# A fill of 320 columns on GpSimd ahead of each of 32 gathers, in a recommender tower on eight cores

### Which function is being tuned?

```
e = stack([tbl_0[ids[:, 0]], ..., tbl_31[ids[:, 31]]], axis=1)   # 1024 x 32 x 64
idx_i, idx_j = triu_indices(32, k=1)                              # 496 pairs
left = einsum('bpd,pde->bpe', e[:, idx_i], W)                     # W: 496 x 64 x 64
z = sum(left * e[:, idx_j], axis=-1)                              # 1024 x 496
h = concatenate([z, dense_ctx], axis=1)
h = maximum(h @ W_top1 + b_top1, 0)                               # 512 -> 512
h = maximum(h @ W_top2 + b_top2, 0)                               # 512 -> 256
y = h @ W_top3                                                    # 256 -> 1
```

### What was edited?

GpSimd writes zeros to 320 columns of a new scratch tile before it issues each gather. Each gather has a strip of its own, nothing reads the tile, and no semaphore is involved.

```diff
+PAUSE = 320
 ...
+        pause = sb("pause", [PART, FIELDS, PAUSE])
 ...
             for f in reversed(range(FIELDS)):
+                nc.gpsimd.memset(pause[:, f, :], 0.0)
                 nc.gpsimd.indirect_dma_start(
                     rows[:, f, :], None, tables[f][:, :],
                     bass.IndirectOffsetOnAxis(ap=ids_sb[:, f:f + 1], axis=0),
                 ).then_inc(fields_in[f // 2], 16)
```

### What does the profiler show before the change?

How to read it: one execution, slowest core, us unless ns; L and a number is a source line. 1 busy time by engine, 2 the same in 40 slices (tenths; PEclk the granted TensorE clock), 3 DMA queues, 4 the chain that set the end, 5 groups by cost and what they waited for, 6 DMA issues and landing times.

```text
span 111.1 us, 1226 instructions; the slowest of 8 cores (88.2 to 111.1 us)
## 1 busy us (share of the span) xinstructions
PE 64.2 (58%) x248; PEld 32.0 (29%) x248; DVE 53.5 (48%) x77; ACT 60.6 (54%) x459; POOL 43.4 (39%) x54
## 2 busy tenths in 40 slices
PE   0000156763000880059999988578877998880892
PEld 0000022111000420032495342123216263470791
DVE  0000013400023000099654899999999999992002
ACT  0400012160000072277657999799999999999410
POOL 2777777777677773000000000007555464410000
PEclk9999999999999999999999999999999669999769
DMA  1399999999999511000000000000000000000000
GB/s 20 78 296 303 333 307 317 339 342 331 323 302 348 188 33 24 0 0 0 0 0 6 0 0 3 0 0 6 0 3 0 0 0 0 0 3 6 0 0 0
DMA packets 4794, 10.86 MB, mean 98 GB/s; under 512 B 1713, under 2 KB 2354, under 8 KB 4786
## 3 DMA queue, kind: packets, MB, share of 16 engines
q1 hardware_dynamic: 2930, 9.72, 26.6%
q0 software_dynamic: 1024, 1.05, 3.9%
q10 hardware_dynamic: 832, 0.01, 0.4%
HBM read 10.78 MB, written 0.00 MB: 97 GB/s over the span
## 4 chain that ended last, share of the span: by engine, by line
ACT 30%; another core or an unknown queue 21%; issue 20%; PE 18%; DVE 9%; ACTq 0%
ACT prod L390 28%; PE left L289 12%; DVE prod L334 8%; PE left L307 3%; PE left L267 1%; DVE z L347 1%; PE turned L247 1%; PE turned L315 1%; ACT x_stat L381 1%; ACT zT L377 1%; ACT h2T L410 0%; PE turned L259 0%; DVE y_sb L362 0%; ACTq L409 0%
## 5 line engine op out<-in xcount | busy, mean ns | idle before, releaser
L289 PE MATMUL left<-w,x_stat 64*128 64x512 f32 (+4 forms) x174 | 47.6, 634 | 23.6 <-issue 12.7
L334 DVE TENSOR_TENSOR prod<-left,rows 128x1024 f32<-128x1024 f32 (+3 forms) x36 | 37.1, 1039 | 46.3 <-remote 23.5
L390 ACT ACTIVATE prod<-prod 128x64 f32<-128x64 f32 x216 | 51.9, 245 | 5.0 <-issue 3.4
L390 ACT ACTIVATION_READ_ACCUMULATOR prod<-prod 128x1 f32 x216 | 41.2, 191 | 2.0 <-issue 2.0
L224 POOL DMA_INDIRECT rows<-in_tbl,ids_sb x32 | 30.3, 948 | 11.0 <-issue 8.5
L289 PEld LDWEIGHTS left<-w,x_stat 64*128 64x128 f32 x174 | 20.9, 241 | 41.6 <-issue 22.4
L233 POOL TENSOR_TENSOR prod<-prod 128x320 f32<-128x320 f32 (+2 forms) x16 | 12.4, 778 | 42.4 <-DVE prod L334 42.4
L381 ACT COPY x_stat<-turned 128x128 f32<-128x128 f32 x16 | 4.1, 258 | 34.6 <-PE turned L247 18.2
L347 DVE TENSOR_REDUCE z<-prod 128x10 f32<-128x320 f32 (+5 forms) x36 | 18.9, 531 | 0.0
L247 PE MATMUL turned<-ident,rows 128*128 128x128 f32 x16 | 6.8, 425 | 15.9 <-issue 13.1
L247 PEld LDWEIGHTS turned<-ident,rows 128*128 128x128 f32 x16 | 2.7, 169 | 27.7 <-issue 20.6
(11 more groups left out here) (13 smaller groups left out, 4.1 us busy)
## 6 DMA issues: line engine op xcount, KB each, us to landing
w<-in_W SPq DMA_DIRECT2D x8, 736.0 KB
w<-in_W SPq DMA_DIRECT2D x2, 704.0 KB
w<-in_W_top SPq DMA_DIRECT2D x1, 1024.0 KB
rows<-in_tbl,ids_sb POOLq DMA_INDIRECT x32
w<-in_W_top SPq DMA_DIRECT2D x1, 512.0 KB
w<-in_W SPq DMA_DIRECT2D x1, 448.0 KB, 7.1
w<-in_W SPq DMA_DIRECT2D x1, 192.0 KB, 4.1
b<-in_b_top ACTq DMA_DIRECT2D x1, 2.0 KB, 1.8
```

The source lines that it names most:

```text
L289: last = nc.tensor.matmul(left[:, s % RING, bank, k:k + count, :].rearrange("p n e -> p (n e)"), x, w[at, DIM * place:DIM * (place + count ...
L334: nc.vector.tensor_tensor(out.rearrange("p h n e -> p h (n e)"), factor.rearrange("p h n e -> p h (n e)"), fields.unsqueeze(1).broadcast_t ...
L390: last = nc.scalar.activation(terms, terms, ACT.Copy, accum_out=z[:, col:col + 1])
```

### How fast was the old version?

| What | Value |
|---|---|
| Median of 3 runs | 114.42 us |
| The profiled execution's own time | 112.94 us |
| Its span on the slowest core (core 6) | 111.1 us |
| Spans of cores 0 to 3 | 88.4, 88.2, 89.1, 88.8 us |
| Spans of cores 4 to 7 | 111.1, 110.6, 111.1, 110.4 us |
| Busy on core 6: PE, DVE, ACT, POOL | 64.2, 53.5, 60.6, 43.4 us |
| Gathers (POOL, line 224), 32 of them | 30.3 us busy, 948 ns each |
| DMA of core 6: gathers, W and weights | 1.05 MB, 9.72 MB |
| Chain of core 6, "another core or an unknown queue" | 21% |

### What was expected?

The slow die, cores 4 to 7, was taken to set the time, with two long unaccounted waits on core 6. 114.4 us plus 0 to 1 us for the added fills gave 114.9 us, range 107 to 126 us.

### What happened to the run time?

Run time went down by 8.6%.

| | before | after |
|---|---|---|
| Median of 10 runs each | 114.29 us (113.15 to 115.63) | 104.17 us (102.65 to 105.38) |
| Ratio, 95% interval | | 0.914 (0.904 to 0.924) |
| Profiled execution, span of the slowest core | 111.1 us (core 6) | 101.7 us (core 7) |
| Waits of the slowest core's chain that nothing recorded ends | 23.4 us | 9.1 us |
| Cores 0 to 3 | 88.2 to 89.1 us | 92.3 to 93.8 us |

What follows compares the result with a forecast made beforehand.

Steps and rivals of the forecast that it cites:

- a wait of 10 us behind them takes that up, if its end doesn't move: Slow die, start: the first three steps slip 1 to 3 us with the gathers, and a later long wait absorbs this.
- thinner gathers may disturb the other engines less: Slow die's unaccounted waits: gathers spaced wider could shrink up to 23 us of them; faster by over 2% had chance 0.23.
- The way to slower: Core 6's 12.99 us wait follows the last gather's end, about 11 us later: 125 to 126 us; slower by over 2%: 0.30.
- the late gathers stay off the path: Sixteenth gather, started near 27.4 us, due 38.9; last, at 53, due 88.8: both keep over 10 us of slack.
- the three steps that the prediction named: First three steps, before the long waits: they run at the gathers' pace and slip by 1 to 3 us.
- A term: GpSimd's gathers: a 0.35 us fill added to the 1.25 us pitch gives about 1.6 us, last gather at about 53 us.
- The sum: Whole kernel: 114.4 us plus 0 to 1 us, nothing being removed; 114.9 us predicted.

### Why was the prediction wrong?

It said 114.9 us, within 107 to 126 us, with no change beyond 2% as the likeliest case; the kernel took 104.17 us.

- **The main cause.** With a gather every 1.25 us, TensorE, VectorE and ScalarE were held up on the four cores of one die, for over 20 us in total between 20 and 48 us, and that die sets the time. A fill ahead of each gather widens the pitch to 1.49 us, and of 23.4 us of waits that nothing recorded ends, 9.1 us are left on the slowest core. The time falls with the pitch: 114.3 us at 1.25 us, 105.5 at 1.46, 104.2 at 1.49 and 101.3 at 1.61. With the fills put ahead of the first gather, which starts all gathers 6.5 us later and brings the pitch back to 1.21 us, the kernel took 121.4 us.
- **The step that failed** is "a wait of 10 us behind them takes that up, if its end doesn't move". The long waits were taken for a fixed backdrop that swallows the later gathers, when they were the gathers' own effect. This way was named ("thinner gathers may disturb the other engines less"), but at a chance of 0.23 and with a range that ended at 107 us. The timeline of the kernel before did lean that way. On the held core 6 ScalarE's sums of one step, with no wait between them, came 0.7 or 1.4 us apart from 41 to 48 us, when W's loads were over and the DMA queues moved 21 to 33 GB/s until 44 us and nothing after. So bandwidth is not what held it there. The timeline also shows that the hold-up goes on for 4 us after the last gather's bytes have moved, like a backlog being worked off; what the backlog consists of is not shown.
- **The way to slower**, that the end of the wait follows the last gather, is half true and cost nothing here. With the fills first, one core's wait ended at 56.1 us, 8 us behind its last gather; with the change it ended at 50.6 us in place of 47.3, but began only at 41.8.
- **That the late gathers stay off the path was right**, though with less slack than the 10 us claimed for the sixteenth and the last gather. That slack was counted from a gather's start, and a gather took 6.5 us from issue to landing, so the sixteenth had 5 us. On the cores that are not held, no turn of a later block waited for a gather. Up to the 14th, which is further than the three steps that the prediction named, the gathers do set the pace, and the cores that are not held lost 4 us (88.2 to 89.1 us became 92.3 to 93.8), 5 having been predicted.
- **A term was mis-sized.** The pitch was put at 1.6 us and the last gather at 53 us; they were 1.49 and 50.2 us. The fill took 0.38 us (0.35 estimated), but 0.13 us of it was taken back from the idle time ahead of the gather, which shrank from 0.30 to 0.17 us.
- **The sum.** The slowest core's chain can be compared from the point where it goes over to ScalarE's sums for good: 70.8 us before, 61.1 us after. Ahead of it the waits that nothing recorded ends fell from 23.4 to 9.1 us, 14.3 us less, and all the rest grew from 47.3 to 52.0 us; 3.9 us of that is the later start of the 14th gather (19.38 and 23.26 us). From there to the end it is 40.3 and 40.6 us. Together the span shrank by 9.4 us.

**What stays open.** First, whether the kernel is held at all when nothing records it. The executions of the changed kernel and of the experiments are on record with the span and the clock of each core, so they were recorded while they ran. Where the engines are held, records of landed transfers are missing, and the more so the tighter the pitch: of some 819 per core, 176 to 234 are left on the slow die at 1.25 us, 431 to 594 at 1.46, 481 to 649 at 1.49, and 694 to 708 at 1.61, where no long wait is left (252 to 324 at 1.21, where the gathers began 6.5 us later). The other die has 813 or more in these runs. Either one cause both holds the engines and loses the records, or the making of the records, 16 for each gather's landing, is itself what holds the engines. No run here tells these apart.

Second, which part of a gather instruction does it, and by what path it reaches the other engines, was not isolated. It is neither the bytes nor the rows: with 64 rows per gather the time was 114.5 us, with 128-byte pieces 113.0 us, with W's loads left out 113.4 us. What all these share is 32 instructions of 0.90 to 0.95 us on GpSimd at a pitch of 1.17 to 1.25 us, each with its completion counted on a semaphore. The Trainium skill, "DMA: Bandwidth & Descriptors", under "Why a DMA increments its semaphore by 16 and not by 1", says that for a DMA issued from GpSimd all 16 engines post the increment, whatever the transfer's shape. The trace agrees: with 64 rows per gather the cores that are not held have 807 to 818 records of landings, and 813 to 819 with 128 rows. So the counting was the same for a gather of half the rows, and the run with 64 rows does not speak against it as the cause; but GpSimd's work per gather was nearly unchanged too, so the two are not told apart. Why one die is held and the other is not, and why it was cores 4 to 7 in the first profiles and cores 0 to 3 in the later ones, no run here shows. The experiments ran on two chips, both with cores 0 to 3 held; the chip of the first profiles is not on record, so a difference between chips is possible.

### What carries over to other kernels?

When several engines of one core stall in the same stretch, with waits that no recorded instruction ends and instructions dripping out of a stream that has no waits, look for what else goes on at a steady beat there, and compare the dies. A stream of small gathers can be such a beat: here its rate counted, not its bytes. Try a pitch a little wider before touching anything on the critical path, and weigh it against the few gathers that do gate the start. Count the trace's own records too: where landings are missing on the slow cores alone, a wait "that nothing recorded ends" may be a wait for work that was long done. The gain here is that of a recorded kernel, and it should be timed again without the recording before it is relied on.

### What did the runs show of the hardware that was not expected?

- A short instruction between two gathers costs less than its length: 0.38 us of fill added 0.25 us to the pitch. A fill of one partition lasts nearly as long as one of 128 (0.35 and 0.38 us), and in a row each took 6.49 / 21 = 0.31 us.
- The hold-up sets in late and is steep in the pitch. VectorE's first long wait of that kind began at 19 to 24 us at a pitch of 1.25 us. At 1.49 us one core waited for 8.8 us from 41.8 us on and another for 2.7 us from 41.0 us on; at 1.61 us there was none.
- A semaphore increment can be late by itself. On a held core the matmuls of a step ended at 25.19 us and VectorE, which needed nothing else, went on at 32.64 us; the next such step's matmuls ended by 38.96 us and VectorE went on at 47.34 us.
- Matmuls took 1.5 to 1.9 times as long on some cores while the granted clock reads 1.00, that is 2.4 GHz. Mean times of the 64-column matmuls, core 6 of the kernel before after its long waits, and core 0 in its own run through the same work:

```profile
L289 PE MATMUL left<-w,x_stat 64*128 64x64 f32 x16 | 3.5, 411 | 0.0
```

```profile
L289 PE MATMUL left<-w,x_stat 64*128 64x64 f32 x16 | 1.9, 269 | 0.0
```

  TensorE of core 6 had been busy for 7.9 of the 26 us before that, and that of core 0 for 10.6 of the 12 us before. But in the run with fills of 460 columns two cores showed the same (4.95 against 2.64 us for 20 matmuls) with no long wait, and ended at 99 us in place of 94. So the slower matmuls are a cost of their own, some 5 us of a span, and what sets them off was not settled. The ratio of 1.9 is near that of the two clock levels, 2.4 and 1.2 GHz, so the granted clock in the rows may be wrong there; no run here decides it.
